# Chunks per run in the adjacency build: four to two

### Which function is being tuned?

```python
dst = jnp.minimum((3125 * jax.random.uniform(key, (100000,)) ** 2.0).astype(jnp.int32), 49999)
_o = jnp.argsort(dst, stable=True)
src, dst = src[_o], dst[_o]
...
def _gcn_conv(h, src, dst, norm, W, b, n):
    hw = h @ W
    msg = norm[:, None] * hw[src]
    return jax.ops.segment_sum(msg, dst, num_segments=n) + b
```

### What was edited?

`RUN` goes from 4 to 2. A run then has two chunks, the one-hot tiles have two buffers each, the chunk list is padded by two chunks in place of four, and the number of runs of a group is rounded up to whole runs of two. The code that uses it is otherwise the same.

```diff
 CHUNKS = 782
-RUN = 4
+RUN = 2
 CHUNKS_PAD = CHUNKS + RUN
...
                     step(nc.vector.tensor_scalar(last[:], last[:], 1.0 / RUN, (RUN - 1) / (2.0 * RUN), ALU.mult, ALU.add))
...
                 hot_src = q("hot_src", [128, RUN, P + 1], BF16)
                 hot_key = q("hot_key", [128, RUN, GW], BF16)
```

### What did one profiled run look like?

One profiled execution on the slowest core, in us unless ns is written; L12 is line 12 of the kernel. 1 busy time (PEld: TensorE's weight loads), 2 busy tenths in 40 slices (PEclk: granted clock), 3 DMA queues, 4 the chain that ended last, 5 costly groups with the idle time before them and its releaser, 6 DMA issues. The chain is left out here.

```text
span 5675.2 us, 89866 instructions
## 1 busy us (share of the span) xinstructions
PE 4185.0 (74%) x24464; PEld 3123.9 (55%) x24515; DVE 2427.2 (43%) x6834; ACT 1017.4 (18%) x1929; POOL 709.4 (12%) x786
## 2 busy tenths in 40 slices
PE   4888755995698898647555600698989989949997
PEld 1333343663585596325333400596967879827775
DVE  6999878997201111440222034303034346523333
ACT  0233412221001102112221200000000014313332
POOL 1000002000000000007777710000011110000000
PEclk9999956776898999869877855798966669969998
DMA  2111202220340151001111312343400000010000
GB/s 88 43 70 72 94 15 60 81 81 26 127 169 15 48 195 69 3 17 40 26 41 35 29 45 71 135 166 112 174 29 0 0 0 0 3 18 12 11 11 23
DMA packets 146497, 319.98 MB, mean 56 GB/s; under 512 B 49017, under 2 KB 100981, under 8 KB 132169
## 3 DMA queue, kind: packets, MB, share of 16 engines
q1 hardware_dynamic: 128075, 303.64, 15.4%
q0 software_dynamic: 18064, 11.99, 2.0%
q10 hardware_dynamic: 274, 3.33, 0.1%
HBM read 243.44 MB, written 76.93 MB: 56 GB/s over the span
## 5 line engine op out<-in xcount | busy, mean ns | idle before, releaser
L1816 POOL DMA_INDIRECT fetched<-node_table,src_idx x512 | 522.5, 1020 | 178.4 <-issue 170.0
L487 DVE TENSOR_SCALAR hot_key<-col_iota,edge_key,neg_group 128x625 bf16<-128x625 int16 x1104 | 486.3, 440 | 0.0
L520 PE MATMUL ps<-hot_key,hot_src 128*126 128x512 bf16 (+1 forms) x2208 | 451.2, 317 | 45.3 <-DVE hot_key L487 21.4
L1022 PE MATMUL ps<-ident,ln_xs 125*128 125x125 f32 x200 | 49.5, 379 | 520.4 <-DVE ln_xs L1006 519.8
L520 PEld LDWEIGHTS ps<-hot_key,hot_src 128*126 128x126 bf16 x2208 | 211.8, 135 | 276.0 <-DVE hot_key L487 242.0
L1885 PE MATMUL ps<-xnT,ew 128*128 x640 | 186.1, 445 | 232.2 <-ACT ehT L1922 208.2
L1022 PEld LDWEIGHTS ps<-ident,ln_xs 125*128 125x128 f32 x200 | 28.8, 189 | 541.3 <-issue 538.1
L2303 PE MATMUL ps<-v,prod 125*128 125x33 f32 x1664 | 300.8, 358 | 27.9 <-DVE prod L2195 22.1
L2303 PEld LDWEIGHTS ps<-v,prod 125*128 125x128 f32 x1664 | 298.1, 283 | 31.2 <-issue 23.7
L485 DVE TENSOR_SCALAR hot_src<-col_iota,src_low 128x125 bf16<-128x125 int16 x1104 | 281.1, 255 | 38.9 <-PE ps L520 33.6
L1885 PEld LDWEIGHTS ps<-xnT,ew 128*128 128x128 f32 x640 | 121.5, 196 | 292.1 <-ACT ehT L1922 225.4
(11 more groups left out here) (472 smaller groups left out, 7107.4 us busy)
## 6 DMA issues: line engine op xcount, KB each, us to landing
adjacency<-counts SPq DMA_DIRECT2D x125, 312.5 KB, 2.2
agg0a_adj<-adjacency SPq DMA_DIRECT2D x25, 1562.5 KB, 6.6
agg1a_adj<-adjacency SPq DMA_DIRECT2D x25, 1562.5 KB
agg1b_adj<-adjacency SPq DMA_DIRECT2D x25, 1562.5 KB, 6.6
agg0b_adj<-adjacency SPq DMA_DIRECT2D x15, 1562.5 KB, 6.8
own_in<-own_rows SPq DMA_DIRECT2D x34, 512.0 KB
spare<-adjacency SPq DMA_DIRECT2D x10, 1562.5 KB
expert_rows<-rows_y SPq DMA_DIRECT2D x100, 125.0 KB
```

Source lines behind the costliest of these rows:

```text
L487: nc.vector.tensor_scalar(hot_key[:, j, :], col_iota[:], edge_key[:, ds(chunk, 1)], neg_group[:, ds(group, 1)], ALU.subtract, ALU.is_equal ...
L520: last = nc.tensor.matmul(sums[:, b:e], hot_src[:, j, :], hot_key[:, j, b:e], start=False, stop=True, skip_group_check=True)
L1022: last = nc.tensor.transpose(ps[:, j, c * P:(c + 1) * P], xs[:, j, c * 128:(c + 1) * 128], ident[0:P, 0:P])
L1816: pool.indirect_dma_start(out=fetched[:, q, j, :], out_offset=None, in_=node_table, in_offset=bass.IndirectOffsetOnAxis(ap=src_idx[:, q, j ...
```

### How long did it take before?

| | |
|---|---|
| median of three runs | 5692.09 us (5685.71 to 5702.71) |
| profiled execution | 5676.97 us, its span 5675.2 us |
| TensorE busy over the span | 4185.0 us, 74% |
| VectorE busy over the span | 2427.2 us, 43% |
| 100 to 300 us (build) | TensorE 169.59, VectorE 193.45, ScalarE 36.36 us busy, granted clock 1.00 |
| 300 to 500 us (build) | TensorE 162.72, VectorE 187.03, ScalarE 63.98 us busy, granted clock 1.00 |
| 500 to 700 us (build) | TensorE 157.15, VectorE 182.07, ScalarE 78.85 us busy, granted clock 1.00 |
| in the build, VectorE hot_src waiting for TensorE | 33.6 us in 98 waits |

### What did the forecast say?

VectorE paced the build; with two buffers, their return would: 484 x 1.28 + 125 x 0.76 = 715 us for 622, 93 more, shaded to 88 on 5692, giving 5780 us, between 5722 and 5822.

### Faster or slower?

Run time went up by 4.2%.

The changed kernel takes 5955.16 us (median of ten runs, 5914.45 to 6006.65) against 5696.74 us for the kernel before on the same chips: a ratio of 1.0422, 95% interval 1.0386 to 1.0459. The forecast was 5780 us.

What follows compares the result with a forecast made beforehand.

Steps and rivals of the forecast that it cites:

- The padding: Build: rounding groups to two chunks cuts 1104 chunks to about 968 in 484 runs, 46 us less at VectorE's pace.
- That the wait decides: Build: VectorE's added wait for returned buffers outweighs the saved chunks, 93 us more, all on the path; slower 0.88.
- the turn between groups: Build: TensorE needs 1.52 us from a group's last weight load to the next first, adding 0.76 us per group.
- TensorE's clock: Build: TensorE's clock is at its full level and TensorE waits for the one-hots; the round trip used rows from there.
- my 715 us: Build after the change: 484 x 1.28 + 125 x 0.76 = 715 us, against 622 before.
- The round trip at full clock: Build: a buffer's way from VectorE through TensorE and back takes about 1.28 us per two chunks, against VectorE's 1.19.
- an instruction of ScalarE: Build: some 0.05 us taken off the buffer's return for the extra instruction that ScalarE issues.
- VectorE's own pace: Build: chunks follow after 0.51 us inside a run and 0.68 at its end; 1.19 us per pair.
- the shading: Whole kernel: the 93 us loss lowered to 88 us, because the round trip's last term is an upper bound.

### Why was the prediction right about the side and wrong about the size?

**The main cause.** VectorE writes one-hots into buffers that TensorE must have used before. With two buffers it comes round to one before TensorE has given it back. The kernel before with only its buffers cut from four to two, runs and chunks unchanged, spends 925.0 us in the build instead of 622.3, and takes 5990 us in place of 5696. From there to runs of two the build loses 75 us again (925.0 to 849.6 us), with 136 empty chunks fewer to work on. This splits the build's growth of 227 us in two, 303 - 75; it does not check it, since both parts meet in the 925.0 us. The two-buffer builds are also slower because TensorE runs at its lower clock in most of them, as told below, so the 303 us hold both the wait and the clock that came with it.

**The padding: right in number.** I counted 968 chunks in 484 runs; there are 968. I put its worth at 46 us at VectorE's pace. Between the two builds with two buffers, where the round trip sets the pace, it was 75 us.

**That the wait decides: right.** I said that the buffers' return and the turn between groups outweigh the padding. VectorE's wait for TensorE rose from 33.6 to 305.3 us, and this wait is on the critical path: what lies between the build and the linear-attention matmuls only moved later (3953.0 us before, 3951.4 after).

**TensorE's clock: the step that failed.** I summed the build as 484 round trips of a pair of buffers and 125 turns between groups, 715 us in all. I took the full clock, seen in the build before, for the build after, and so built the round trip from rows at that level. But TensorE's weight loads now wait 426.0 us for VectorE in place of 242.0, and a load is busy 0.149 us at a granted clock of 0.50 where it was 0.094 at 1.00; by the mean load of 0.142 us the build is at the lower level for an estimated 87% of its time. The lower level stretches the round trip from 1.38 to 1.68 us. With one useless matmul of 512 columns added per run, the clock stayed at 1.00 and the build took 753.8 us instead of 849.6: 96 of the 135 us by which the build missed my 715 us are this. The Trainium skill, "TensorE: Matmul & The Clock Gate", section "What's actually happening", says that the lower clock is the default and that activity lifts it; the trace agrees, with loads of 0.095 us once the extra matmul fills the wait. That page's "Seeing it yourself" warns that trace events of the clock gate have been unreliable; here the column showed 1.00 from 90 to 340 us while loads took the 0.148 us of the lower level.

**The round trip at full clock: undersized.** I took 1.28 us, out of the 0.65 us from the first one-hot to the weight load and 0.63 from there to the return. The first part measured 0.66 and the second 0.71, and a run took 1.38: 484 x 0.10 = 48 us more. The second part was 0.68, which I called an upper bound, less 0.05 for an instruction of ScalarE; no run shows that 0.05, and the return measured more than the bound. The turn between groups was put too high for it: after a group's last load the next one's first came 1.48 us later, and with the longer round trip a group adds 0.51 + 1.48 - 1.38 = 0.61 us, not 0.76, 19 us less over 125 groups. With 10 us for the outer loop, an allowance that I haven't found in a trace, 484 x 1.38 + 125 x 0.61 + 10 = 754 us, and the kernel with the added matmul, its clock at 1.00, measured 753.8. I also shaded 93 us down to 88, the wrong way.

**VectorE's own pace: misread, without weight in the sum.** I read 0.68 us between two chunks as the price of a run's end and 1.19 us as VectorE's own time for a pair, its floor. In the kernel before, eight chunks in two runs follow each other evenly:

```profile
401.81 0.26 DVE L485 TENSOR_SCALAR hot_src<-col_iota,src_low 128x125 bf16<-128x125 int16 x1 [0.21 <-PE ps L520]
402.33 0.25 DVE L485 TENSOR_SCALAR hot_src<-col_iota,src_low 128x125 bf16<-128x125 int16 x1
402.85 0.25 DVE L485 TENSOR_SCALAR hot_src<-col_iota,src_low 128x125 bf16<-128x125 int16 x1
403.36 0.25 DVE L485 TENSOR_SCALAR hot_src<-col_iota,src_low 128x125 bf16<-128x125 int16 x1
403.88 0.25 DVE L485 TENSOR_SCALAR hot_src<-col_iota,src_low 128x125 bf16<-128x125 int16 x1
404.40 0.25 DVE L485 TENSOR_SCALAR hot_src<-col_iota,src_low 128x125 bf16<-128x125 int16 x1
404.91 0.25 DVE L485 TENSOR_SCALAR hot_src<-col_iota,src_low 128x125 bf16<-128x125 int16 x1
405.43 0.25 DVE L485 TENSOR_SCALAR hot_src<-col_iota,src_low 128x125 bf16<-128x125 int16 x1
406.25 0.26 DVE L485 TENSOR_SCALAR hot_src<-col_iota,src_low 128x125 bf16<-128x125 int16 x1 [0.22 <-PE ps L520]
```

The step is 0.52 us through all of 401.81 to 405.43 us, and only the turn of a group is longer. The floor of a pair is 1.04 us, so a buffer had to be back within that, and not within 1.19 us, for the wait to vanish.

**What stays open.** The build explains 227 of the 258 us between the medians; the other 31 are not traced to a stage. Of the 175 us by which the forecast missed, 135 lie in the build and these 31 outside it; the last 9 are the shading and the median of the kernel before, 5696.74 us in place of the 5692.09 that I started from. In the profiles another 105 us lie in the linear-attention matmuls, which the change doesn't touch: 285.7 us before, 390.8 us after. But that stage took 390.8 us with the extra matmul, 327.7 us with runs of three and three buffers, and 285.6 to 285.9 us in three more kernels: runs of four with two buffers (5990 us), and runs of two and of four with twice the buffers, addressed from registers (5965 and 5911 us). Two of these are as slow as the changed kernel. In these seven profiles, one of each kernel, it doesn't follow the change; where it is long, in the changed kernel, the clock column shows 0.50 for the first 150 us of it, and 1.00 in the kernel before. What decides it was not found. Nor was a kernel run with runs of two and four buffers at fixed addresses, which would show the shorter runs without the early return.

### What carries over to other kernels?

Before cutting the depth of a ring between two engines, write down the round trip of one buffer (writer's start, signal, reader's first load, reader's end, signal back) and compare it with the time in which the writer fills the others; then add the reader's longest pause, here the 1.5 us turn between groups, which needs more depth than the steady loop. In this kernel three buffers were enough for the loop and not quite for the turns, and two for neither. When the change makes TensorE wait in each turn of a loop, price its work a second time at the lower clock: here that was 1.68 us a run in place of 1.38.

### What did the runs show of the hardware?

- TensorE can stay at its lower level through waits of under a microsecond. In the changed build, near 300 us, its weight loads waited 0.23 and 0.86 us in turn at that level; one more matmul of 512 columns per run, with nothing else changed, kept the clock at 1.00 and saved 96 us.
- The granted clock column can say 1.00 over a long stretch at the lower level (90 to 340 us in the changed kernel, and the whole build of the kernel with runs of two and four buffers addressed from registers, whose shortest weight load was 177 ns against 132 in the kernel before). The durations of like weight loads are the check.
- TensorE can also be busy throughout and at the lower level. In the changed kernel's attention stage (columns: PE, PEld, DVE, ACT, POOL busy, clock, DMA share, GB/s):

```profile
4930.00:5030.00 100.00, 100.00 (x497) 100.00 (x497) 30.31 (x91) 24.07 (x41) 3.18 (x10) 0.50 0.00 0
5130.00:5280.00 150.00, 143.53 (x1342) 141.73 (x1340) 85.52 (x251) 64.19 (x111) 7.01 (x21) 0.98 0.01 3
```

- Operand addresses from registers can be dear in such a loop. With runs of four and eight buffers picked by the parity of the run, TensorE has one register step of 62 ns (median) for each matmul, VectorE has register steps too, and the build took 824.2 us where four buffers at fixed addresses took 622.3. What share of this is the steps and what share the lower clock, which the column shows in part of it, was not separated.
